# Two layers of normalise and convolve: layer 1's normalised parts half a step sooner, and TensorE's loop over four images a turn

## The edit

Two parts. ScalarE and GpSimd take layer 1's tiles in another place: tile t of unit s - 16 is split in half t of step s, where before half 0 took tile 1 of unit s - 17 and half 1 took tile 0 of unit s - 16. In the step that ends layer 1's statistics of an image (every sixteenth), half 0 takes none and half 1 takes both, behind the square root. TensorE's loop over images 2 to 14, of one image a turn, becomes a loop of three turns of four images (2 to 13), and image 14 is written out with the last one.

```diff
+TURN = 4
...
+        def split1_tiles(s, t):
+
+            if not has(s - LAG + SPLIT1):
+                return ()
+            if out0_event(s) is None:
+                return (t,)
+            return ((), range(TU))[t]
...
         @block.scalar
...
-            def split1(k):
-                g, t = divmod(k - 1 - (LAG - SPLIT1) * TU, TU)
-                if has(g):
-                    split_tile(1, g, t)
+            def split1(s, t):
+                for tile in split1_tiles(s, t):
+                    split_tile(1, s - LAG + SPLIT1, tile)
...
-                    split1(k)
+                    split1(s, t)
...
         @block.gpsimd
...
-                    g1, t1 = divmod(s * TU + t - 1 - (LAG - SPLIT1) * TU, TU)
-                    if has(g1):
-                        low_part(1, g1, t1)
+                    for tile in split1_tiles(s, t):
+                        low_part(1, s - LAG + SPLIT1, tile)
...
         @block.tensor
...
-            with pe.Fori(2, NS - 1) as n:
-                for u in range(NU):
-                    step(n, u)
-            for s in range(G - NU, LAST_STEP + 1):
+            with pe.Fori(0, (NS - 3) // TURN) as i:
+                for r in range(TURN):
+                    for u in range(NU):
+                        step(i * TURN + (2 + r), u)
+            for s in range((2 + (NS - 3) // TURN * TURN) * NU, LAST_STEP + 1):
                 step(*place(s))
```

## The program it belongs to

```python
def _forward(x, ...):                      # layer 0, on the normalised x
    g = jnp.mean(x, axis=(2, 3))
    h = jax.nn.relu(g @ gw1.T + gb1)
    glog = h @ gw2.T + gb2
    slog = jnp.einsum('bchw,nc->bnhw', x, sw) + sb[None, :, None, None]
    weights = jax.nn.softmax(glog[:, :, None, None] + slog, axis=1)
    # w: the two largest of the four weights, renormalised
    out = x * w[:, 0:1]
    out = out + _conv2d(x, k1, kb1, 1) * w[:, 1:2]
    out = out + _conv2d(x, k2, kb2, 2) * w[:, 2:3]      # dilation 2
    out = out + _avgpool3x3(x) * w[:, 3:4]
    return out

x = x + _forward(_gn(x), ...)                           # layer 0
x = x + _L1_conv_ref(_gn(x), weight, bias)              # layer 1, 3 x 3
```

## Where the time went without the edit

| | before |
|---|---|
| time, median of 3 | 4943.86 us (4939.79 to 4947.43) |
| the profiled execution's own time | 4916.51 us |
| its span | 4914.7 us |
| TensorE busy | 4410.3 us (90%) |
| VectorE busy | 3921.4 us (80%) |
| ScalarE busy | 2881.1 us (59%) |
| GpSimd busy | 2398.4 us (49%) |
| mean granted TensorE clock | 0.98 |
| DMA share, 2000 to 3600 us | 0.81 |
| chain of waits, largest shares | PE 27%, DMA 21% (all seams<-norm), issue 14%, DVE 13%, POOL 13% |

### Profiler output for the unedited kernel

One profiled execution on the slowest core, in us unless ns is written; L12 is line 12 of the kernel. 1 busy time (PEld: TensorE's weight loads), 2 busy tenths in 40 slices (PEclk: granted clock), 3 DMA queues, 4 the chain that ended last, 5 costly groups with the idle time before them and its releaser, 6 DMA issues.

```text
span 4914.7 us, 206107 instructions
## 1 busy us (share of the span) xinstructions
PE 4410.3 (90%) x86720; PEld 2369.1 (48%) x86720; DVE 3921.4 (80%) x8955; ACT 2881.1 (59%) x4719; POOL 2398.4 (49%) x2052
## 2 busy tenths in 40 slices
PE   4889999899998999989998999999999899999986
PEld 2544455444454445444444444544445445455542
DVE  7998888778887887878877878788888788788762
ACT  3566566556565565656655666556556566556654
POOL 2555455444544445445444444444445455455542
PEclk9999999999999999999999999999999999999999
DMA  6668888788887878878887778887878878877765
GB/s 187 162 151 225 214 214 218 207 216 226 212 214 204 213 211 223 224 201 211 214 226 209 205 211 214 215 224 206 210 212 214 223 208 220 214 205 196 199 170 165
DMA packets 350719, 1018.85 MB, mean 207 GB/s; under 512 B 74608, under 2 KB 93264, under 8 KB 349776
## 3 DMA queue, kind: packets, MB, share of 16 engines
q1 hardware_dynamic: 349776, 1005.30, 77.7%
HBM read 257.38 MB, written 134.22 MB: 80 GB/s over the span
## 4 chain that ended last, share of the span: by engine, by line
PE 27%; DMA 21%; issue 14%; DVE 13%; POOL 13%; ACT 6%; SPq 4%; ACTq 0%; POOLq 0%; DVEq 0%
DMA seams<-norm 21%; PE p_l L890 11%; PE p_v L890 9%; POOL norm L792 6%; POOL base L802 5%; PE p_w L881 3%; ACT norm L712 3%; POOL base L799 2%; PE p_dil L900 2%; SPq L325 2%; DVE image L581 1%; DVE bst L398 1%; ACT scaled L702 1%; PE p_pool L910 1%; DVE p_v L608 1%
## 5 line engine op out<-in xcount | busy, mean ns | idle before, releaser
L792 POOL TENSOR_TENSOR norm<-scaled,norm 128x512 f16<-128x512 f32 x1024 | 1119.4, 1093 | 2281.2 <-ACT norm L712 2272.4
L750 ACT ACTIVATE rw<-p_w 128x512 f32<-128x512 f32 x1536 | 865.8, 595 | 1844.6 <-PE p_w L881 1823.7
L890 PE MATMUL p_l<-norm,w_l 128*32 128x512 f16 x9216 | 1126.3, 389 | 332.0 <-DMA seams<-norm 309.6
L890 PE MATMUL p_l<-seams,w_l 128*32 128x512 f16 x9216 | 1127.3, 389 | 0.0
L890 PE MATMUL p_v<-seams,w_v 128*32 128x512 f16 x9216 | 1115.0, 385 | 0.0
L890 PE MATMUL p_v<-norm,w_v 128*32 128x512 f16 x9216 | 1113.2, 385 | 0.0
L900 PE MATMUL p_dil<-dil_wins,w_v 128*32 128x512 f16 x18432 | 1088.3, 378 | 0.0
L702 ACT ACTIVATE scaled<-image,coef 128x512 f32<-128x512 f32 x1024 | 829.2, 810 | 98.7 <-POOL norm L792 49.8
L890 PEld LDWEIGHTS p_l<-norm,w_l 128*32 128x32 f16 x9216 | 453.5, 96 | 835.9 <-issue 385.7
L712 ACT ACTIVATE norm<-image,coef 128x512 f16<-128x512 f32 x1024 | 824.7, 805 | 5.0 <-DMA seams<-norm 5.0
L597 DVE SCALAR_TENSOR_TENSOR image<-p_l,image 128x512 f32<-128x512 f32 x512 | 352.1, 688 | 579.1 <-PE p_l L890 579.1
(11 more groups left out here) (90 smaller groups left out, 5441.9 us busy)
## 6 DMA issues: line engine op xcount, KB each, us to landing
seams<-norm SPq DMA_DIRECT2D x832, 325.0 KB, 4.9
dil_wins<-norm SPq DMA_DIRECT2D x1856, 130.0 KB, 3.5
image<-in_x SPq DMA_DIRECT2D x256, 512.0 KB, 5.5
out_y<-image SPq DMA_DIRECT2D x256, 512.0 KB, 4.2
xs<-in_x SPq DMA_DIRECT2D x468, 256.0 KB, 5.3
seams<-norm SPq DMA_DIRECT2D x192, 260.0 KB, 4.3
dil_wins<-norm SPq DMA_DIRECT2D x192, 97.5 KB, 2.9
seams<-norm SPq DMA_DIRECT2D x192, 65.0 KB, 4.5
```

Source lines behind the costliest of these rows:

```text
L750: nc.scalar.activation(rw[m][:], p_w[spread_bank(k % TU, m)][:], ACT.Copy, scale=UNSCALE[m]).then_inc(rw_ready, 1)
L792: nc.gpsimd.tensor_tensor(dst[:, :, LO, :], scaled[layer][:], dst[:, :, HI, :], ALU.subtract).then_inc(lo_ready[layer], 1)
L890: last = mm(dst[b * C:b * C + C, :, :], weights[:, kw, wp, tap * C:tap * C + C], rows, start=m == 0, stop=m == len(todo) - 1)
```

## Measured

Run time went down by 6.8%.

The changed kernel takes 4610.02 us (median, 4600.95 to 4617.8) against 4945.65 us for the kernel before: a ratio of 0.932, interval 0.930 to 0.934. It is 335.6 us faster. The forecast was 4585 us, in a range of 4520 to 4690.

A forecast was written before the change was run, and what follows sets the result against it. TensorE, busy 90% of the span, was taken to set the pace, its largest wait being for layer 1's seam windows. Terms of -275, -65, -50, +20 and +10 sum to -360 us: 4585 us, between 4520 and 4690.

The forecast's parts named there:

- The seam wait: TensorE's 309.6 us wait for layer 1's seam windows before p_l: nine tenths gone by earlier SyncE issue, -275 us.
- The rival: SyncE's list and DMA queues, not GpSimd, keep seam windows late: 309.6 us stay, 4975 us; chance of slower 0.03.
- The clock: TensorE's p_l at half clock after waits over 5 us: of about 98 us loss, -65 us.
- The loop's turns: TensorE's image loop turns 3 times, not 13, at about 5.2 us of issue each: -50 us.
- The crowded step: Step ending layer 1's statistics: two tiles behind the root, 2.7 us more on ScalarE and GpSimd, partly absorbed: +20 us.
- its unfavourable case: Step ending layer 1's statistics costs its full 5 us per image, 80 us, with the time at 4975 us.
- VectorE and the DMA queues: VectorE, 80% busy, and the DMA queues, near 81%, come closer to setting the pace: +10 us.

## Looking back

### Why the prediction was right, and where a step was off

The main cause of the 335.6 us is that SyncE copies layer 1's rows to the other partitions half a step sooner, so that TensorE hardly waits for them any more ahead of layer 1's products (p_l): that wait fell from 309.6 us to 20.1 us. With every split in its new place and only these copies held back to their former moment, the wait was 292.8 us again and the kernel took 4898.82 us, 0.9965 of the time before.

**The seam wait: sized rightly.** The forecast took nine tenths of 309.6 us as gone, 275 us; it was 289.5. The reasoning was that the wait was short (1.5 us on average over 208 steps) while SyncE had finished its own list 1.8 us before it could issue these copies (2249.20 and 2250.97), so that even SyncE's next limit left it time enough. What SyncE waits for after the change bears that out: 244.7 us for GpSimd (1030.2 before), 432.5 us for the pooling products (73.0 before). The rival, that SyncE's list and the DMA queues would keep the copies late, fell. The copies did land later behind their issue, a median of 5.5 us in place of 4.9, with the DMA engines 87% busy in the middle of the run instead of 81%; with over 10 us between issue and use that cost nothing.

**The clock: a fitting size, from a row read wrongly.** The forecast said that after a wait of over 5 us the next p_l ran at half clock (3.39 us in place of 2.14), and took 65 of some 98 us of loss by slow clock as recoverable. The row of 5.72 us that it read is the copy's own time. TensorE's wait ahead of that p_l was 2.29 us; it was 1.94 us ahead of the p_l that ran at full clock, whose copy took 6.01 us. Only 2 of the 208 waits were longer than 5 us (5.22 and 5.58). The wait in the timeline of the kernel before, and then the granted clock (third figure from the end) in a stretch of each of the two p_l:

```profile
2220.03 0.40 PE L890 MATMUL p_l<-norm,w_l 128*32 128x512 f16 x2 [2.29 <-DMA seams<-norm]
```

```profile
2220.90:2222.90 2.00, 2.00 (x24) 0.85 (x20) 0.00 (x0) 0.00 (x0) 0.53 (x1) 0.50 0.83 180
2257.60:2259.80 2.20, 2.15 (x44) 1.17 (x48) 0.15 (x1) 0.00 (x0) 1.80 (x2) 1.00 1.03 227
```

These are the two levels, 1.2 and 2.4 GHz. The Trainium skill gives an idle array the lower and a busy one the higher (TensorE: Matmul & The Clock Gate, Part 1: The HAM clock gate); the trace agrees on the levels.

By the mean granted clock the loss was 98 us ((1 - 0.980) x 4914.7) and is 51 us ((1 - 0.989) x 4599.1), some 48 us less. TensorE's busy time fell by 54.8 us, but that is not all clock: it fell by 41.0 us with the earlier split alone, where the granted clock rose only to 0.982. A p_l behind a wait at full clock takes 2.14 us in the chain, and one with no wait ahead of it 1.96 us, as in this row of the changed kernel:

```profile
2275.23 1.96 PE p_l L898 x36
```

With 199 seam waits fewer this makes some 36 us of busy time that went with them; the forecast had no term for it. So the clock gave back between 19 us (54.8 less 36) and 48 us, all estimates from these figures, and some 23 us more that the crowded step, below, took away again. The 65 us of the forecast lie within the 42 to 71 us that this makes; no run sizes it closer. Nor did it all come from the seam waits, behind which the forecast looked for it: the longer loop alone raised the granted clock from 0.980 to 0.986.

**The loop's turns: sized rightly, and fully on the path.** The forecast was 50 us for ten turns fewer. The longer loop alone took 51 us off (35 to 67 by the interval), with the idle ahead of the first products of a step falling from 68.1 to 18.2 us. Slow clock is a part of what the turns cost, as the granted clock of that run shows. It did not matter, as far as these runs can tell, whether the seam wait stood beside it: the two parts' ratios, 0.948 and 0.990, multiply to 0.938, and both together gave 0.932 and 0.936 on two chips. The Trainium skill puts a compare-and-branch at about 108 ns (Advanced Engine Details and Errata, Control Flow Timing); measured here is about 5 us of idle at each turn of this loop, so the branch itself can't be most of it. What the rest is was not tried.

**The crowded step: the term that was mis-sized.** In the step that ends layer 1's statistics two tiles are split behind the square root. The forecast took 2.7 us of added work per image, partly absorbed by ScalarE's idle time, as +20 us over 16 images; its unfavourable case took 5 us per image, for which it named no row. Nothing was absorbed: TensorE waited 46.0 us in 15 waits, 3.1 us on average (1.9 to 4.5), for ScalarE to copy the per-pixel weights out (rw), and slow clock came with them. Without the crowding the kernel took 55 us less (4553.78 against 4608.82 us on one chip). ScalarE's average idle share, 37%, said nothing about this half step. ScalarE's timeline in the changed kernel, in such a step, shows why, with TensorE's wait behind it:

```profile
3381.74 1.28 ACT L695 ACT_TABLE_LOAD   x1
3383.03 0.20 ACT L695 ACTIVATE st<-st 128x1 f32<-128x1 f32 x1
3383.14 0.35 ACT L742 COPY w_row<-p_misc 128x256 f16<-128x256 f16 x1
3386.34 0.81 ACT L712 ACTIVATE scaled<-image,coef 128x512 f32<-128x512 f32 x1 [2.85 <-DVE coef L504]
3387.07 0.80 ACT L722 ACTIVATE norm<-image,coef 128x512 f16<-128x512 f32 x1
3389.48 0.81 ACT L712 ACTIVATE scaled<-image,coef 128x512 f32<-128x512 f32 x1 [1.62 <-POOL norm L801]
3390.20 0.80 ACT L722 ACTIVATE norm<-image,coef 128x512 f16<-128x512 f32 x1
3390.91 1.06 ACT L759 ACTIVATE rw<-p_w 128x512 f32<-128x512 f32 x2
```

```profile
3391.53 0.62 PE L889 MATMUL p_w<-w_row,sel 128*32 128x256 f16 x8 [3.34 <-ACT rw L759]
```

In this half step ScalarE has no slack: the table load and the wait for the coefficients (2.85 us) have used it up before the first tile. In the kernel before, rw followed the first tile's norm directly (in one such step norm started at 3931.21 and rw at 3931.91). Now the second tile first waits for GpSimd to read the one `scaled` buffer of layer 1, and rw starts 3.1 us after the point where it could have started (3390.91 against 3387.07 + 0.7). TensorE's wait is about that long. Moving the second tile half a step later moved the wait and kept its size (46.6 us, 4602.57 us).

**VectorE and the DMA queues: +10 us, about right as far as the waits show.** TensorE's wait for VectorE's residual stayed (21.8 and 22.0 us), and the one for the statistics grew from 4.3 to 10.8 us (16.9 us in another profile of the changed kernel). A price of the DMA queues does not show by itself.

**What the forecast did not have.** Issue waits of up to 3.1 us in the middle of the steps come to 32.0 us ahead of the convolution and pooling products (p_dil, p_v, p_l and p_pool) in the changed kernel. They and the crowded step's surplus of 35 us (55 against 20) come to more than the 25 us between 4585 and 4610. Against them stand the seam wait's extra 14 us and the some 36 us of busy time that went with the seam waits. So misses of both signs in part cancelled, and the nearness of 4585 to 4610 owes something to luck.

### What to carry to other kernels

A wait that recurs each step with a mean of 1.5 us can be removed almost whole (20.1 of 309.6 us were left here) by issuing the transfer half a step sooner, if the queue that issues it has slack of its own: read what that queue waits for, and what it would wait for next. Where one step in sixteen must do two pieces of work in one half, price it by that half's own timeline, with its table loads, its waits and its single buffers, and not by the engine's idle share: here 3.1 us on average came through undiminished, and slow clock with it. In a chain of waits, read the engine's own wait from its timeline, since the row of a transfer shows the transfer's time (5.72 us where TensorE waited 2.29). A turn of this long TensorE loop cost about 5 us where TensorE set the pace, so fewer, longer turns paid at once.

### What the runs showed of the hardware that was not expected

One VectorE instruction, the sum of two f32 inputs in SBUF (expo's two halves into top, 128x64), took a median of 225 ns in the kernel before and 996 ns in the changed one. VectorE's busy time rose by 131.2 us at the same 8955 instructions, of which this line is 113 us (271 to 711 ns on average, 256 times). The tile's rows, before and then after, have the durations in ns as least, median and greatest:

```profile
L550 DVE TENSOR_TENSOR top<-expo x256: 224/225/1001, 57.9 to 4739.5; 128x64 f32<-128x64 f32 x128
```

```profile
L560 DVE TENSOR_TENSOR top<-expo x256: 224/996/1002, 57.3 to 4430.6; 128x64 f32<-128x64 f32 x128
```

In the changed kernel's timeline such an instruction ends when a GpSimd one does (2207.34 and 2207.26):

```profile
2206.02 1.24 POOL L801 TENSOR_TENSOR norm<-scaled,norm 128x512 f16<-128x512 f32 x1
...
2206.34 1.00 DVE L560 TENSOR_TENSOR top<-expo 128x64 f32<-128x64 f32 x1
```

With the copies held back, and the splits in their new place, its mean was 240 ns again: it is the timing of the two engines against each other that matters, not the list of work. That GpSimd is the cause was not tried by itself. The Trainium skill says that GpSimd shares its SBUF interface with VectorE and that VectorE instructions with two SBUF inputs contend for it (GPSIMD Engine Reference, Specifications); the trace agrees. VectorE has become 88% busy by it, but TensorE still sets the pace.

The issue waits in the middle of the steps, ahead of p_dil, p_v, p_l or p_pool, came with the end of the seam wait. With the copies held back, longer loop and all, there are none; with the longer loop alone they come to 3.6 us, with the earlier split alone to 15.9 us, and with both to 32.0 us. So the longer loop alone brings hardly any, but it may have a part in those of the changed kernel. They do not simply grow with the pace either: without the crowded step, at 4553.78 us, they come to 27.5 us. What TensorE lacks in them stays open.
